# Linear attention's first tiles issued among the last groups of a shift FFN, with buffers and banks of their own

### Which function is being tuned?

```python
def _L0_ffn_ref(x, W_r, W_k, W_v, mu_r, mu_k):
    x_prev = jnp.concatenate([jnp.zeros((B, 1, C), x.dtype), x[:, :-1, :]], axis=1)
    xr = mu_r * x + (1.0 - mu_r) * x_prev
    xk = mu_k * x + (1.0 - mu_k) * x_prev
    r = jax.nn.sigmoid(jnp.einsum('btc,dc->btd', xr, W_r))
    k_act = jnp.square(jax.nn.relu(jnp.einsum('btc,dc->btd', xk, W_k)))
    return r * jnp.einsum('btc,dc->btd', k_act, W_v)

def _L1_attn_ref(x, Wq, bq, Wk, bk, Wv, bv, Wo, bo):      # 16 heads of 8
    q, k, v = heads(x @ Wq.T + bq), heads(x @ Wk.T + bk), heads(x @ Wv.T + bv)
    q, k = elu(q) + 1.0, elu(k) + 1.0
    kv_cum = jnp.cumsum(k[..., :, None] * v[..., None, :], axis=2)
    k_cum = jnp.cumsum(k, axis=2)
    num = jnp.einsum('bhsd,bhsde->bhse', q, kv_cum)
    den = jnp.einsum('bhsd,bhsd->bhs', q, k_cum)
    return (num / (den[..., None] + EPS)).transpose(0, 2, 1, 3).reshape(B, S, D) @ Wo.T + bo

x = _layernorm(x + _L0_attn_ref(x, ...), axis=-1)
x = _layernorm(x + _L0_ffn_ref(x, ...), axis=-1)
x = _layernorm(x + _L1_attn_ref(x, ...), axis=-1)
x = _layernorm(x + _L1_ffn_ref(x, ...), axis=-1)
```

### What does the change do?

On TensorE, ACT and VectorE the first linear tiles' copies, transposes and projections move among the shift FFN's groups 14 and 15, and the wait for all 16 groups goes from the start of the linear stage to the end of its first eight tiles. The linear stage's SBUF buffers no longer overlay those of the shift FFN, and its PSUM banks (and those of the last FFN) are renumbered; its statistics get tiles of their own (`mv3`, `st3`). GpSimd normalises groups 0 to 13 as before; for groups 14 and 15 it forms only a scale and a shift per token (`scale_ffn`), and ACT applies them in `norm_ffn`, one tile behind each of the first eight linear tiles. The count of nonzero low weight parts (`low_any`, `low_sum`, `low_count`) and the memset of `va3` move ahead of the shift FFN's last groups.

```diff
--- before.py
+++ after.py
@@ buffers
-        own_stage.close()
         xg3 = [st(f"xg3{i}", [P, P]) for i in range(2)]
...
+        rsg = [st(f"rsg{i}", [P, GT]) for i in range(2)]
+        shiftg = [st(f"shiftg{i}", [P, GT]) for i in range(2)]
+        mv3 = [st(f"mv3{i}", [P, 2]) for i in range(2)]
+        st3 = st("st3", [P, 6])
@@ TensorE
-            XT, QKV, SUMS, OT, Y3 = psum[0], psum[1], psum[2:5], psum[5], psum[6]
-            pe.wait_ge(x2_ready, GROUPS)
+            XT, QKV, SUMS, OT, Y3 = psum[4], psum[5], (psum[6], psum[7], psum[0]), psum[2], psum[3]
...
             def shift_ffn(g, h, ahead=True):
+                last = isinstance(g, int) and g == GROUPS - 1
...
                 if ahead:
                     turn_x2(g + 2)
+                if last:
+                    project3(0)
                 pe.wait_ge(f_ka, g + 1)
...
-            shift_ffn(GROUPS - 2, 0, ahead=False)
-            shift_ffn(GROUPS - 1, 1, ahead=False)
             pe.wait_ge(w4_ready, PIECES + 1)
             pe.matmul(psum[7][:, 0:1], ones, low_sum[:], start=True, stop=True).then_inc(low_counted, 1)
-            for t in range(2):
-                turn_x3(t, t)
-                project3(t)
-            turn_x3(2, 0)
+            shift_ffn(GROUPS - 2, 0, ahead=False)
+            turn_x3(0, 0)
+            shift_ffn(GROUPS - 1, 1, ahead=False)
+            turn_x3(1, 1)
+            project3(1)
+            turn_x3(2, 0)
+            pe.wait_ge(low_known, 1)
             batch3(0)
...
-            T4, U4, V4, L4, Y4 = psum[0], psum[1:3], psum[3:5], psum[5:7], psum[7]
+            T4, U4, V4, L4, Y4 = psum[4], psum[6:8], (psum[0], psum[5]), psum[2:4], psum[1]
@@ ACT
+            def norm_ffn(h, t):
+                if t == 0:
+                    act.wait_ge(f_scale, h + 1)
+                last = act.activation(tile_of(X, (GROUPS - 2 + h) * GT + t), zt[h][:, t, :], ACT.Identity,
+                                      bias=shiftg[h][:, t:t + 1], scale=rsg[h][:, t:t + 1])
+                if t == GT - 1:
+                    last.then_inc(x2_ready, 1)
...
             def batch3(n):
...
                     denominators(t)
+                    if isinstance(n, int) and n == 0:
+                        norm_ffn(k // GT, k % GT)
...
-            for n in (BATCH - 2, BATCH - 1):
-                group2(2 * n, 0)
-                group2(2 * n + 1, 1)
-            act.wait_ge(x2_ready, GROUPS)
-            act.wait_ge(low_known, 1)
+            group2(GROUPS - 4, 0)
+            group2(GROUPS - 3, 1)
+            act.wait_ge(x2_ready, GROUPS - 4)
             stage_x3(0, 0)
             stage_x3(1, 1)
+            group2(GROUPS - 2, 0)
             act.wait_ge(l_ones, 1)
             read_x3(0)
             stage_x3(2, 0)
+            group2(GROUPS - 1, 1)
             features(0, 0)
             read_x3(1)
             stage_x3(3, 1)
             features(1, 1)
             read_x3(2)
             round_kv(0, 0)
             batch3(0)
+            act.wait_ge(x2_ready, GROUPS)
@@ VectorE
             def group2(g, h, ahead=True):
...
                 link(dve.scalar_tensor_tensor(out=z, in0=z, scalar=0.5, in1=X[:, bass.ds(GT * g, GT), :],
                                               op0=ALU.mult, op1=ALU.add))
+                if not ahead:
+                    elu(0, 0)
                 statistics(z, mvp[h], GT, f_stats)
...
             windows(dve, steps, link, LINKS)
+            dve.wait_ge(w4_ready, PIECES)
+            link(dve.tensor_scalar(low_any[:], low_any[:], 0.0, None, ALU.not_equal))
+            dve.tensor_reduce(low_sum[:], low_any[:], AX.X, ALU.max).then_inc(w4_ready, 1)
+            for i in range(2):
+                ins = dve.memset(va3[i][:], 1.0)
+            ins.then_inc(l_ones, 1)
...
+            dve.wait_ge(low_counted, 1)
+            dve.tensor_copy(low_count[:], psum[7][0:1, 0:1]).then_inc(low_known, 1)
             group2(GROUPS - 2, 0)
             group2(GROUPS - 1, 1, ahead=False)
...
-            dve.wait_ge(x2_ready, GROUPS)
...
-            elu(0, 0)
             elu(1, 1)
             low_kv(0, 0)
             batch3(0)
@@ GpSimd
-            with pool.Fori(1, BATCH) as n:
+            with pool.Fori(1, BATCH - 1) as n:
                 link.before(n - 1, 4)
                 for h in range(2):
                     norm2(2 * n + h, h)
-            link.after(BATCH - 1, 4)
+            link.after(BATCH - 2, 4)
...
+            def scale_ffn(h):
+                pool.wait_ge(f_stats, GROUPS - 1 + h)
+                pool.tensor_tensor(shiftg[h][:], mvp[h][:, :, 0], minus[:].to_broadcast([P, GT]), ALU.mult)
+                link(pool.tensor_tensor(rsg[h][:].unsqueeze(2), mvp[h][:, :, 1:2], eps[:].unsqueeze(2), ALU.add))
+                link(pool.tensor_tensor(rsg[h][:], rsg[h][:], half[:], ALU.pow))
+                pool.tensor_tensor(shiftg[h][:], shiftg[h][:], rsg[h][:], ALU.mult).then_inc(f_scale, 1)
...
             products(0, 0)
+            scale_ffn(0)
             products(1, 1)
+            scale_ffn(1)
             low_kv(0, 0)
             batch3(0)
```

More of the change, by code:

```diff
@@ L229, in build @@
         low_counted, low_known = sem("low_counted"), sem("low_known")
+        f_scale = sem("f_scale")
         dve_own, pool_own, act_own = sem("dve_own"), sem("pool_own"), sem("act_own")
@@ L481, in out_project, with turn_x3, project3 @@
                 pe.matmul(Y, onT[2 * i + 1][:], wos[1][:], start=False, stop=True).then_inc(y_done, 1)
+            XT, QKV, SUMS, OT, Y3 = psum[4], psum[5], (psum[6], psum[7], psum[0]), psum[2], psum[3]
+            def turn_x3(t, k):
+                pe.wait_ge(l_xg, t + 1)
+                wait(pe, l_xT, t)
+                pe.transpose(XT[:, 0:P], xg3[k % 2][:], ident).then_inc(l_tr, 1)
+            def project3(t):
+                pe.wait_ge(l_xT, t + 1)
+                wait(pe, l_phi, t)
+                pe.matmul(QKV[:, 0:3 * P], ones_b[:], b3[:, 0:3, :].rearrange("p c n -> p (c n)"), start=True, stop=False)
+                pe.matmul(QKV[:, 0:3 * P], xT3[:], wqkvT[:].rearrange("p c n -> p (c n)"),
+                          start=False, stop=True).then_inc(l_qkv, 1)
@@ new lines, in sums @@
+            def sums(k, part, matrix, start):
+                lo, hi = SPLIT[part]
+                exact, rounded = matrix
+                if part == 0:
+                    return pe.matmul(SUMS[0][:, 0:(hi - lo) * NE * HD], exact, kv[k % 4][:, lo:hi].rearrange("p h e d -> p (h e d)"),
+                                     start=start, stop=True, skip_group_check=True)
+                for kvx in (kvh, kvl):
+                    mm = pe.matmul(SUMS[part][:, 0:(hi - lo) * NE * HD], rounded[:],
+                                   kvx[k % 2][:, lo:hi].rearrange("p h e d -> p (h e d)"),
+                                   start=start and kvx is kvh, stop=True, skip_group_check=True)
+                return mm
@@ new lines, in upto, with behind, turn_o3 @@
+            def upto(t, k, part):
+                pe.wait_ge((l_kv, l_kvl, l_kvl2)[part], t + 1)
+                wait(pe, l_read, 3 * (t - 1) + part + 1)
+                sums(k, part, (upper, upper_r), start=k == 0).then_inc(l_cum, 1)
+            def behind(t, k, part):
+                pe.wait_ge(l_read, 3 * t + part + 1)
+                sums(k, part, (lower, lower_r), start=False)
+            def turn_o3(t):
+                pe.wait_ge(l_o, t + 1)
+                wait(pe, l_oTs, t)
+                pe.transpose(OT[:, 0:P], o3[:], ident).then_inc(l_oT, 1)
@@ new lines, in out_project3, with batch3 @@
+            def out_project3(t):
+                pe.wait_ge(l_oTs, t + 1)
+                wait(pe, l_yread, t)
+                pe.matmul(Y3[:, 0:P], ones_b[:], b3[:, 3, :], start=True, stop=False)
+                pe.matmul(Y3[:, 0:P], ident, tile_of(X, t), start=False, stop=False)
+                pe.matmul(Y3[:, 0:P], oT3[:], woT[:], start=False, stop=True).then_inc(l_y, 1)
+            def batch3(n):
+                for k in range(PER_BATCH):
+                    t = PER_BATCH * n + k
+                    for part in range(3):
+                        upto(t, k, part)
+                    if there(t + 2):
+                        project3(t + 2)
+                    if there(t + 3):
+                        turn_x3(t + 3, k + 1)
+                    if there(t - 1):
+                        turn_o3(t - 1)
+                    if k < PER_BATCH - 1:
+                        for part in range(3):
+                            behind(t, k, part)
+                    if there(t - 1):
+                        out_project3(t - 1)
@@ L566, in _ @@
                 shift_ffn(2 * n + 1, 1)
-            shift_ffn(GROUPS - 2, 0, ahead=False)
-            shift_ffn(GROUPS - 1, 1, ahead=False)
             pe.wait_ge(w4_ready, PIECES + 1)
             pe.matmul(psum[7][:, 0:1], ones, low_sum[:], start=True, stop=True).then_inc(low_counted, 1)
-            XT, QKV, SUMS, OT, Y3 = psum[0], psum[1], psum[2:5], psum[5], psum[6]
```

(225 more changed lines are left out.)

### What does the profiler show before the change?

How to read it: one execution, slowest core, us unless ns; L and a number is a source line. 1 busy time by engine, 2 the same in 40 slices (tenths; PEclk the granted TensorE clock), 3 DMA queues, 4 the chain that set the end, 5 groups by cost and what they waited for, 6 DMA issues and landing times.

```text
span 1490.0 us, 43046 instructions
## 1 busy us (share of the span) xinstructions
PE 1392.3 (93%) x13530; PEld 985.6 (66%) x13530; DVE 1154.2 (77%) x2839; ACT 1080.0 (72%) x2411; POOL 918.2 (62%) x1422
## 2 busy tenths in 40 slices
PE   6999999999999999999886999999997999999996
PEld 4666666666666666666553666666665888888885
DVE  5788787878887887878695999999995666676663
ACT  4888888888888888887553556655655777777774
POOL 2656565666656565656787899999982343444343
PEclk9999999999999999999997999999998999999999
DMA  3100000000000000000000000000000000000000
GB/s 97 64 15 11 14 11 14 11 11 14 11 14 11 14 11 14 11 14 4 1 0 1 1 2 0 0 0 0 0 1 2 8 7 14 14 14 7 14 14 22
DMA packets 32823, 18.02 MB, mean 12 GB/s; under 512 B 3600, under 2 KB 31376, under 8 KB 32784
## 3 DMA queue, kind: packets, MB, share of 16 engines
q1 hardware_dynamic: 31776, 17.07, 3.9%
q10 hardware_dynamic: 1008, 0.46, 0.1%
HBM read 13.33 MB, written 4.19 MB: 12 GB/s over the span
## 4 chain that ended last, share of the span: by engine, by line
PE 67%; DVE 18%; POOL 5%; issue 5%; ACT 2%; POOLq 2%; DVEq 1%; DMA 0%; ACTq 0%
PE bank L666 22%; PE bank L460 9%; PE bank L431 7%; PE bank L419 7%; DVE bank L1279 5%; DVE prod L1270 4%; PE bank L404 4%; PE bank L440 3%; PE bank L449 3%; DVE kvl L1260 2%; PE bank L424 2%; PE bank L406 2%; PE bank L405 2%; DVE mxT L1100 2%; POOL rs L1387 2%
## 5 line engine op out<-in xcount | busy, mean ns | idle before, releaser
L1094 DVE TENSOR_REDUCE m<-bank 128x4 f32<-128x512 f32 x512 | 328.6, 683 | 54.6 <-PE bank L419 46.1
L794 ACT ACTIVATE probs<-bank 128x1024 f32<-128x1024 f32 x256 | 248.2, 1022 | 43.3 <-PE bank L449 40.5
L1416 POOL TENSOR_TENSOR kx<-kT,cst 128x512 fp32r<-128x512 f32 x128 | 133.3, 1041 | 164.6 <-ACT kT L773 149.0
L776 ACT ACTIVATE qx<-bank,bqs,cst 128x128 f32<-128x128 f32 x512 | 194.2, 478 | 0.0
L1539 POOL TENSOR_TENSOR hal<-gated,hah 128x512 fp32r<-128x512 f32 x64 | 82.0, 1292 | 180.0 <-ACT hah L977 180.0
L460 PEld LDWEIGHTS bank<-probs,vz 128*32 128x32 f32 x4096 | 104.0, 109 | 96.7 <-DVE on L1109 51.2
L1503 POOL TENSOR_TENSOR kv<-va,phi 128x1152 f32<-128x1152 f32 x64 | 157.3, 2458 | 8.0 <-DVE phi L1253 8.0
L419 PE MATMUL bank<-kx,qr 32*128 32x512 f32 x512 | 138.0, 496 | 22.5 <-DVE mxT L1100 20.0
L431 PE MATMUL bank<-qx,kT 32*128 32x512 f32 x1024 | 154.8, 617 | 0.0
L986 ACT ACTIVATE hid<-bank,scol 128x512 f32<-128x512 f32 x128 | 88.4, 691 | 86.3 <-PE bank L666 86.1
L460 PE MATMUL bank<-probs,vz 128*32 128x128 f32 x4096 | 138.4, 276 | 0.7 <-DVE on L1109 0.7
(11 more groups left out here) (199 smaller groups left out, 3811.4 us busy)
## 6 DMA issues: line engine op xcount, KB each, us to landing
xTw<-in_xT SPq DMA_DIRECT2D x64, 64.0 KB, 1.8
X<-in_x SPq DMA_DIRECT2D x64, 64.0 KB, 1.8
out_y<-X SPq DMA_DIRECT2D x16, 256.0 KB, 2.3
w<-in_h1T SPq DMA_DIRECT2D x1, 1024.0 KB, 8.2
w<-in_h2T SPq DMA_DIRECT2D x1, 1024.0 KB, 10.4
cst<-in_cst SPq DMA_DIRECT2D x1, 392.0 KB, 3.7
w<-in_w3T SPq DMA_DIRECT2D x1, 256.0 KB, 2.9
w<-in_w1T SPq DMA_DIRECT2D x1, 256.0 KB, 3.2
```

The costliest lines, as they stand in the source:

```text
L776: last = act.activation(qx[r][:, j, :], PJ[:, 0:P], ACT.Identity, bias=bqs[b][:, j:j + 1], scale=cst[:, C_MQ + j:C_MQ + j + 1])
L794: act.activation(probs[b][:, 2 * half:2 * half + 2].rearrange("p g j q -> p (g j q)"), S[:, half * 1024:(half + 1) * 1024], ACT.Exp).then_ ...
L1094: dve.tensor_reduce(m32[b][:, g, 0:J], M[:, g % 2 * 512:(g % 2 + 1) * 512].rearrange("p (j k) -> p j k", k=P), AX.X, ALU.max, negate=True) ...
L1416: pool.tensor_tensor(kx[r][:], kT[r][:].unsqueeze(1).to_broadcast([P, J, P]), cst[:, C_MK:C_MK + J].unsqueeze(2).to_broadcast([P, J, P]), ...
```

### What were the times without the change?

| | us |
|---|---|
| median of 3 executions | 1494.08 (1493.26 to 1495.72) |
| profiled execution | 1491.93 |
| its span in the trace | 1490.0 |
| busy TensorE (PE) / VectorE (DVE) / ACT / GpSimd (POOL) | 1392.3 / 1154.2 / 1080.0 / 918.2 |

### What was expected?

A chain through all engines at the hand-over, then GpSimd, was taken to bound the kernel: tile 0's last sums 6.6 us earlier, less 0.4 us for ACT, gives 6.2 us and 1487.9 us, range 1484.8 to 1491.0.

### Faster or slower?

The edit hardly moved the run time (-0.46%).

The changed kernel takes 1487.04 us (median; 1485.16 to 1490.48) against 1494.05 us before (1491.94 to 1497.58): a ratio of 0.9954, 95% interval 0.9941 to 0.9966, or 7.0 us less. The profiled executions have spans of 1485.1 and 1490.0 us. Their difference, 4.9 us, is smaller because the kernel before was profiled in an execution 2.1 us under its median (1491.93 us) and the changed one in an execution at its median. The lead lies ahead of the hand-over: VectorE's first pass over group 15 starts at 800.81 here and at 798.17 before, and its pass over group 0, right after the attention stage that the change leaves alone, at 726.87 and 724.35. So times in the hand-over are counted from the start of the pass over group 15. From there to the end of the span the changed kernel takes 684.3 us and the one before 691.8, 7.5 us more.

A forecast was written before the change was run, and what follows sets the result against it.

The forecast's parts named there:

- A chain, not an engine's throughput, sets the time there: Between shift FFN and linear stage: a chain through all engines sets the time; what the first tiles gain lasts.
- The feature map waits only for VectorE: Tile 0's map: group 15's first pass stays at 798.17, two passes of 0.69 us and the map end near 800.0.
- GpSimd becomes the chain: After tile 0's map: products, scales and low part end about 810; last sums read near 811, not 817.5, 6.6 us earlier.
- 0.4 us for ACT's eight normalisations: First eight linear tiles: ACT gets eight normalisations of about 0.52 us but has slack; 0.4 us charged in all.
- A dip of TensorE's clock of about the old length: At the hand-over: TensorE's low-clock dip about as long as before, merely earlier; nothing counted.
- The way to a slower kernel: Normalisations all delay the sums' rounding (4.2 us), low clock lasts 4 us longer (some 3 us): 1494.7 us; slower 0.04.

### Why was the prediction right?

The forecast was 6.2 us less, 1487.9 us; measured were 7.0 us less, 1487.04 us. The executions spread from 1485.16 to 1490.48 us, so the time alone doesn't confirm the steps; the traces do. **The cause is the hand-over between the stages.** Before, ACT, TensorE and VectorE began the linear attention only after GpSimd had normalised the shift FFN's last group, although the first tile needs only the first group. With the wait moved back and buffers and banks that don't overlap, but no tile issued early and GpSimd normalising as before, the kernel took 1489.22 us, and the last part of tile 0's cumulative sums was read 14.29 us after VectorE's first pass over the last group began, where it had taken 19.34: 5.05 of the 7.65 us that the whole change gains at this point. The first tile's copy, projection and features then run while GpSimd still normalises. Taking the last two groups' normalisation out of GpSimd's queue brought 1.40 more (12.89), and issuing the first tiles among the last groups the last 1.20 (11.69). Without the second of these the third brought nothing there (14.30): the features were ready 5.9 us before GpSimd was free for them. The split is read from one trace of each kernel; the median times of the variants (1488.16 to 1489.48 us) lie within the noise of each other and don't show it.

Point by point:

- *A chain, not an engine's throughput, sets the time there, and what is gained lasts to the end.* Right. Of 7.65 us at tile 0, 7.32 were left at tile 3, where the pace is that of before, and 7.5 at the end of the profiled executions (7.0 between the medians).
- *The feature map waits only for VectorE, whose pass over the last group stays bound to GpSimd's normalisation of group 13.* Right: the first product starts 1.95 us after that pass begins; 2.03 had been forecast. It needs little of the early issue: with the first tiles' work behind the last group, it started after 3.15 us.
- *GpSimd becomes the chain: first product, scales for one group, second product, scales for the other, low part of tile 0, 2.2 + 1.8 + 2.2 + 1.8 + 1.0 us and gaps to about 810.* The mechanism was right: the chain of waits shows GpSimd from 802.76 to 811.45 without a break. With the scales moved behind the low part, which takes no work away, the kernel took 1483.68 us, 0.9927 of the time before. The scales cost the change what they took: the first product came 10.29 us earlier, tile 0's last sums only 7.65, since from one to the other it took 9.74 us where the kernel before took 7.10 and the one with the scales moved 7.03. The size was off: the terms add to 9.0 us and measured 8.7, and the 0.8 us allowed for gaps were not there. That is why 6.6 us had been forecast for this step and 7.65 came.
- *0.4 us for ACT's eight normalisations.* They cost nothing: from tile 1's denominators to tile 6's took 23.70 us with them and 23.75 in the kernel before. Each took 0.48 us in time that ACT spent waiting.
- *A dip of TensorE's clock of about the old length, for which nothing is counted.* The dip was shorter, 10.2 us at the lower level instead of 17.0. Counting nothing was still close: from tile 0's last sums to tile 3's the changed kernel took 15.07 us and the one before 14.74. The dip isn't free: from 811.50 to 819.01 the chain runs through TensorE, and a pair of projection matmuls took 1.49 us at the lower level (812.60) and 0.81 at the higher (818.17). But the kernel before had such pairs at the lower level in its chain too.
- *The way to a slower kernel*, eight delays by ACT and a clock that stays low 4 us longer, needed both; neither came. Its 3 us for 4 us more of low clock were set too high: by the two times of that pair, 4 us at the lower level do the work of some 2 at the higher, so they cost about 2 at most, an estimate.

### What carries over to other kernels?

At a border between two stages, compare what the first tile of the new stage needs with what the wait asks for; if it asks for the last group, buffers and banks that don't overlap and a later wait can be most of the gain, as they were here, and early issue is worth only what the next engine on the chain can take. Then follow the chain again: after this change it ran through GpSimd alone, and putting work that nobody needs yet behind work that somebody waits for gave 2.8 us more at tile 3 (1483.68 us).

### What did the runs show of the hardware?

VectorE's subtraction for the low part (two fp32 inputs of 128x360 from SBUF) takes 0.53 us in the changed kernel, while GpSimd is at its small scales:

```profile
806.15 0.53 DVE L1178 TENSOR_TENSOR kvl<-kv,kvh 128x360 fp32r<-128x360 f32 x1 [0.44 <-ACT kvh L868]
```

With the scales moved behind the low part, GpSimd's second product is running when it starts, and it takes 2.11 us: it ends at 807.31, 0.39 us after the product (804.74 + 2.18 = 806.92). It is so in every run where the two meet at tile 0: in the kernel before it took 2.21 us and ended 0.39 us after the product (816.02 against 815.63),

```profile
813.81 2.21 DVE L1260 TENSOR_TENSOR kvl<-kv,kvh 128x360 fp32r<-128x360 f32 x1 [0.44 <-ACT kvh L902]
```

with the wait moved and GpSimd normalising 1.66 us, ending 0.39 us after it (813.72 against 813.33), and with the tiles early as well 1.65 us, ending 0.38 us after it (817.45 against 817.07). The Trainium skill says, in "SBUF — State Buffer", section "SBUF: two separate sides", that a VectorE operation with two SBUF inputs and a GpSimd operation that reads SBUF exclude each other for the whole instruction, and whichever starts first goes first; these four rows agree, since the product had started first and VectorE's end follows its end by the same 0.38 to 0.39 us each time. So the scales between the products had a side effect of their own: they kept VectorE's part clear of the product. It did not pay in the changed kernel, because there the last sums waited for GpSimd's part (810.55 to 811.45); with the scales moved, the chain of waits runs through VectorE's 2.1 us.
